# More pairs split into high and low parts, low parts shared by GpSimd and VectorE, one accumulator bank a chunk

**Trace summary.** One profiled execution on the slowest core, in us unless ns is written; L12 is line 12 of the kernel. 1 busy time (PEld: TensorE's weight loads), 2 busy tenths in 40 slices (PEclk: granted clock), 3 DMA queues, 4 the chain that ended last, 5 costly groups with the idle time before them and its releaser, 6 DMA issues.

```text
span 1356.4 us, 13276 instructions
## 1 busy us (share of the span) xinstructions
PE 1263.3 (93%) x4028; PEld 717.9 (53%) x4028; DVE 1214.2 (90%) x1085; ACT 522.2 (38%) x685; POOL 444.7 (33%) x393
## 2 busy tenths in 40 slices
PE   0389999999999999999999999999999999999998
PEld 0245555555555555565555555555555555555555
DVE  2189999989998999989999999998999898998996
ACT  0133533444333443335344343443434353432443
POOL 6673034700545005530148103470054500100000
PEclk9999999999999999999999999999999999999999
DMA  6275666545566455556654546664556664554640
GB/s 163 56 242 175 217 222 223 158 170 178 173 217 225 166 176 196 170 185 221 216 181 156 184 155 222 223 200 136 185 172 200 225 210 162 183 188 141 221 156 0
DMA packets 116260, 245.90 MB, mean 181 GB/s; under 512 B 11314, under 2 KB 23587, under 8 KB 112260
## 3 DMA queue, kind: packets, MB, share of 16 engines
q1 hardware_dynamic: 99364, 238.40, 51.4%
q0 software_dynamic: 9984, 2.58, 2.1%
q10 hardware_dynamic: 6880, 4.53, 1.3%
HBM read 232.68 MB, written 12.78 MB: 181 GB/s over the span
## 4 chain that ended last, share of the span: by engine, by line
PE 49%; DMA 33%; issue 5%; DVE 4%; SPq 4%; POOL 3%; ACT 2%; DVEq 0%; ACTq 0%
DMA xb<-x_dram 23%; PE acc L722 20%; PE acc L705 14%; DMA x_dram<-xdup 8%; PE acc L715 5%; PE acc L718 4%; SPq L323 3%; DVE zlow L619 3%; POOL emb L373 3%; ACT xdup L460 1%; PE dup L694 1%; DVE z L613 1%; PE top L744 1%; SPq L317 1%; PE acc L726 1%
## 5 line engine op out<-in xcount | busy, mean ns | idle before, releaser
L722 PE MATMUL acc<-z,w_sb 128*128 128x512 f32 x1408 | 662.6, 596 | 5.0 <-DVE z L613 5.0
L466 ACT ACTIVATE zhigh<-zfull 128x1024 fp32r<-128x1024 f32 x256 | 270.6, 1057 | 530.4 <-DVE zfull L613 524.5
L613 DVE TENSOR_TENSOR z<-xb,h 128x1024 f32<-128x1024 f32 x384 | 459.9, 1211 | 13.6 <-ACT h L480 12.6
L722 PEld LDWEIGHTS acc<-z,w_sb 128*128 128x128 f32 x1408 | 267.0, 190 | 228.6 <-issue 202.3
L373 POOL DMA_INDIRECT emb<-in_tbl,idx x312 | 352.5, 1130 | 107.3 <-issue 100.0
L613 DVE TENSOR_TENSOR zfull<-xb,h 128x1024 f32<-128x1024 f32 x256 | 310.0, 1211 | 56.0 <-DMA xb<-x_dram 56.0
L619 DVE TENSOR_TENSOR zlow<-zfull,zhigh 128x1024 fp32r<-128x1024 f32 x256 | 322.4, 1259 | 6.6 <-ACT zhigh L466 6.5
L715 PE MATMUL acc<-zhigh,whigh 128*128 128x512 f32 x512 | 290.5, 567 | 0.0
L715 PE MATMUL acc<-zhigh,wlow 128*128 128x512 f32 x512 | 201.2, 393 | 0.0
L705 PE MATMUL acc<-z,w_sb 117*128 117x512 f32 (+1 forms) x448 | 197.9, 593 | 1.2 <-DVE z L602 1.2
L718 PE MATMUL acc<-zlow,whigh 128*128 128x512 f32 x512 | 166.7, 407 | 27.6 <-DVE zlow L619 27.3
(11 more groups left out here) (67 smaller groups left out, 392.3 us busy)
## 6 DMA issues: line engine op xcount, KB each, us to landing
xb<-x_dram SPq DMA_DIRECT2D x128, 1024.0 KB, 5.4
z<-x_dram SPq DMA_DIRECT2D x31, 1792.0 KB
xb<-x_dram SPq DMA_DIRECT2D x32, 768.0 KB, 9.9
x_dram<-xdup SPq DMA_DIRECT2D x32, 390.0 KB
xb<-x_dram SPq DMA_DIRECT2D x64, 128.0 KB, 10.5
emb<-in_tbl,idx POOLq DMA_INDIRECT x312, 3.4
w_sb<-in_w ACTq DMA_DIRECT2D x10, 128.0 KB, 5.0
xb<-in_w ACTq DMA_DIRECT2D x8, 128.0 KB, 5.1
```

The costliest lines, as they stand in the source:

```text
L466: act.activation(zhigh[:, grp.slot, :, :], zfull[:, grp.wait_slot, :, :], ACT.Copy).then_inc(high_ready, 1)
L613: dve.tensor_tensor(dst, xb[:, 2 * g:2 * g + 2, :], h[:, :].unsqueeze(1).broadcast_to([128, 2, N]), ALU.mult).then_inc(ready, 1)
L722: ins = pe.matmul(acc, w12_sb[:, WHOLE.index((layer, g)), i, :], z[:, grp.slot, i, :], start=(g == 0 and i == 0), stop=False)
```

**Starting point.**

| | us |
|---|---|
| time, median of 3 runs (1353.03 to 1356.02) | 1355.47 |
| profiled execution's own time | 1358.29 |
| its span | 1356.4 |
| TensorE busy | 1263.3 (93%) |
| VectorE busy | 1214.2 (90%) |
| ScalarE busy | 522.2 (38%) |
| GpSimd busy | 444.7 (33%) |
| VectorE waiting for xb (L613, zfull), in all | 56.0 |
| ScalarE, one evacuation of 64x512 to h (two per evacuation) / to dir | 0.650 / 0.681 |
| ScalarE, one xdup copy | 0.59 |
| VectorE, the three products of layer 0 of a chunk | 4.01 |
| VectorE, one 64x512 subtraction (L642) | 0.69 |

**Computes.**

```python
h = x                                   # x: [1024, 39, 16]
for i, (W, b) in enumerate(zip(Ws, bs)):          # three layers, L = 128
    Wr = W.reshape(F0, Fk, L)           # Fk = 39, 64, 64
    z = jnp.einsum('bfd,bgd->bfgd', x, h)
    cur = relu(jnp.einsum('bfgd,fgl->bld', z, Wr) + b[None, :, None])
    h, direct = cur[:, :64], cur[:, 64:]          # last layer: direct = cur
    outs.append(direct)
z = jnp.concatenate(outs, axis=1).sum(-1)         # [1024, 256]
h = relu(concat([z, dense_ctx]) @ W_top1 + b_top1)
y = relu(h @ W_top2 + b_top2) @ W_top3
```

**Change tried.** Each layer's ten groups are now walked in another order and have kinds: T (the odd tile and the half tile, now first), then P and V in turn, eight split pairs, then one whole pair W. In both P and V ScalarE makes zhigh. For P the full product lies in SBUF (zfull, four slots) and GpSimd subtracts; for V it lies in PSUM (zp, one slot of two banks) and VectorE subtracts. So a chunk has 16 split pairs (before 8), of which VectorE subtracts 8 and GpSimd 8. VectorE's next V product waits for the subtraction of the one before. TensorE makes the low pass of a group three groups later. The two layers and layer 0 of a chunk share one PSUM bank, and chunks alternate between two. The gathers are cut into seven parts, one after each layer; the quad of xb with the odd tile is loaded first, and the reload of z0 is put behind the last quad.

```diff
-SPLIT_GROUPS = ((2, 4, 6, 8), (2, 4, 6, 8))
-WHOLE_RING = 4
+ORDER = (9, 8, 0, 1, 2, 3, 4, 5, 6, 7)
+KINDS = ("TPVPVPVPVW", "TPVPVPVPVW")
+QUAD_ORDER = (4, 0, 1, 2, 3)
+WHOLE_RING = 2
+POOL_RING = 4
 SPLIT_RING = 4
...
-GATHER = ((0, F // 3), (F // 3, 2 * F // 3), (2 * F // 3, F))
+GATHER = (0, 5, 11, 16, 22, 27, 34, F)
+GATHERED_AHEAD = 3
 EARLY = 30
-LOW_LAG = 2
-EVACUATE0_AT = 5
-EVACUATE2_AT = 3
+VECTOR_LAG = 2
+LOW_LAG = 3
+HALF_AT = 2
...
-        zfull = sb("zfull", [128, WAITING, 2, N])
+        ztile = sb("ztile", [128, N])
+        zfull = sb("zfull", [128, POOL_RING, 2, N])
...
-        acc0 = psum("acc0", [128, N])
-        acc1 = psum("acc1", [128, N])
-        acc2 = psum("acc2", [128, N])
+        acc = psum("acc", [128, 2, N])
+        zp = psum("zp", [128, 2, N])
...
+            def low_part(grp):
+                pool.wait_ge(high_ready, grp.split)
+                wait_past(pool, low_done, grp.low_free)
+                pool.tensor_tensor(zlow[:, grp.slot, :, :], zfull[:, grp.pool_slot, :, :],
+                                   zhigh[:, grp.slot, :, :].bitcast(FP32), ALU.subtract).then_inc(pool_low, 1)
...
+                for layer in range(2):
+                    done = 0
+                    for o in range(XPAIRS):
+                        if KINDS[layer][o] != "P":
+                            continue
+                        low_part(Group(s, q, layer, o, last))
+                        if layer == 0 and done == SUM2_AT and not (first_tile(bt) and q == 0):
+                            sum_second(bt if q else bt - 1, (q - 1) % CPB, s - 1)
+                        if layer == 1 and done == SUM01_AT:
+                            sum_first(bt, q, s)
+                        done += 1
+                    gather_part(bt, q, layer)
...
+                act.wait_ge(full_ready, grp.split)
+                wait_past(act, main_done, grp.high_free)
+                wait_past(act, pool_low, grp.pool_before)
+                wait_past(act, vector_low, grp.vector_before)
+                src = zfull[:, grp.pool_slot, :, :] if grp.kind == "P" else zp[:, :, :]
+                act.activation(zhigh[:, grp.slot, :, :], src, ACT.Copy).then_inc(high_ready, 1)
+
+            def high_half(s, layer):
+
+                act.wait_ge(half_ready, 2 * s + layer + 1)
+                wait_past(act, half_done, 2 * s + layer)
+                act.activation(zlast[:, :], zp[:, 0, :], ACT.Copy).then_inc(half_high, 1)
...
+                for o in range(XPAIRS):
+                    if o == EVACUATE2_AT and not (isinstance(s, int) and s == 0):
+                        evacuate2(bt if q else bt - 1, s - 1, (q - 1) % CPB)
+                    if (0, o) in SPLIT:
+                        high_part(Group(s, q, 0, o, last))
...
+                high_half(s, 1)
+                for o in range(XPAIRS):
+                    if (1, o) in SPLIT:
+                        high_part(Group(s, q, 1, o, last))
+                    if o == EVACUATE0_AT and not last:
                         evacuate0(s, (bt, q + 1) if q < CPB - 1 else (bt + 1, 0))
+                    if o == DUP_AT and two_more(bt, q):
                         dup_copy(s + 2)
...
+            def product(h, s, grp):
+                g, wide = ORDER[grp.o], h[:, :].unsqueeze(1).broadcast_to([128, 2, N])
+                x = xb[:, 2 * g:2 * g + 2, :]
+                if grp.kind == "T":
+
+                    wait_past(dve, main_done, grp.tile_free)
+                    dve.tensor_tensor(ztile[:, :], xb[:, T1 - 2, :], h[:, :], ALU.mult).then_inc(tile_ready, 1)
+                    wait_past(dve, vector_low, len(places("V")) * s + sum(place[0] < grp.layer for place in places("V")))
+                    dve.tensor_tensor(zp[:, 0, :], xb[:, T1 - 1, :], h[:, :], ALU.mult).then_inc(half_ready, 1)
+                elif grp.kind == "P":
+                    wait_past(dve, pool_low, grp.pool_done - POOL_RING)
+                    dve.tensor_tensor(zfull[:, grp.pool_slot, :, :], x, wide, ALU.mult).then_inc(full_ready, 1)
+                elif grp.kind == "V":
+                    wait_past(dve, vector_low, grp.vector_done - 1)
+                    dve.wait_ge(half_low, 2 * s + grp.layer + 1)
+                    dve.tensor_tensor(zp[:, :, :], x, wide, ALU.mult).then_inc(full_ready, 1)
                 else:
+                    wait_past(dve, main_done, grp.slot_free)
+                    dve.tensor_tensor(z[:, grp.slot, :, :], x, wide, ALU.mult).then_inc(whole_ready, 1)
 
             def low_part(grp):
...
+                dve.wait_ge(high_ready, grp.split)
+                wait_past(dve, low_done, grp.low_free)
+                dve.tensor_tensor(zlow[:, grp.slot, :, :], zp[:, :, :],
+                                  zhigh[:, grp.slot, :, :].bitcast(FP32), ALU.subtract).then_inc(vector_low, 1)
+
+            def low_half(s, layer):
+
+                dve.wait_ge(half_high, 2 * s + layer + 1)
+                dve.tensor_tensor(zlast[H:128, :], zp[H:128, 0, :], zlast[H:128, :].bitcast(FP32),
+                                  ALU.subtract).then_inc(half_low, 1)
+
+            def products(h, s, q, layer, last):
+
+                waiting = None
+                for o in range(XPAIRS):
+                    if layer == 0 and o % 2 == 0:
+                        k = QUAD_ORDER[o // 2]
+                        dve.wait_ge(xb_in[k], 16 * (3 if k == QUADS - 1 else 1) * (s + 1))
+                    grp = Group(s, q, layer, o, last)
+                    if waiting and grp.kind == "V":
+                        low_part(waiting)
+                        waiting = None
+                    product(h, s, grp)
+                    if o == 1:
+                        low_half(s, layer)
+                    if waiting and o >= waiting.o + VECTOR_LAG:
+                        low_part(waiting)
+                        waiting = None
+                    if grp.kind == "V":
+                        waiting = grp
+                if waiting:
+                    low_part(waiting)
...
+                    k = SPLIT.index((grp.layer, grp.o))
+                    pe.wait_ge(high_ready, grp.split)
                     for i in range(2):
                         for part in (whigh, wlow):
+                            ins = pe.matmul(bank, part[:, k, i, :], zhigh[:, grp.slot, i, :], start=False, stop=False)
+                ins.then_inc(main_done, 1)
+
+            def low_pass(bank, grp):
...
+            def layer12(bt, s, q, layer, last, between):
+                bank = acc[:, q % 2, :]
+                for o in range(XPAIRS):
+                    main_part(bank, s, Group(s, q, layer, o, last))
+                    if o == HALF_AT:
+                        half_pass(bank, s, layer)
+                    if (layer, o - LOW_LAG) in SPLIT:
+                        low_pass(bank, Group(s, q, layer, o - LOW_LAG, last))
+                    between(o)
+                for o in range(XPAIRS - LOW_LAG, XPAIRS):
+                    if (layer, o) in SPLIT:
+                        low_pass(bank, Group(s, q, layer, o, last))
```

More of the change, by code:

```diff
@@ L41, with places @@
 TAIL_ROW = STEP * (T1 - 1) % F
-SPLIT_GROUPS = ((2, 4, 6, 8), (2, 4, 6, 8))
-WHOLE_RING = 4
-SPLIT_RING = 4
-SPLIT = tuple((layer, g) for layer in range(2) for g in SPLIT_GROUPS[layer])
-WHOLE = tuple((layer, g) for layer in range(2) for g in range(XPAIRS) if (layer, g) not in SPLIT)
-WAITING = 4
+ORDER = (9, 8, 0, 1, 2, 3, 4, 5, 6, 7)
[3 more added lines that the diff above has]
+POOL_RING = 4
+SPLIT_RING = 4
+def places(kinds):
+    return tuple((layer, o) for layer in range(2) for o in range(XPAIRS) if KINDS[layer][o] in kinds)
+SPLIT = places("PV")
+WHOLE = places("W")
+LAST_SPLIT = tuple(max(o for layer_, o in SPLIT if layer_ == layer) for layer in range(2))
+SPLITS = tuple(sum(place[0] == layer for place in SPLIT) for layer in range(2))
 K_TOP = 272
@@ L194, in build, with mains @@
         block = ctx.enter_context(nc.Block())
-        def zi(s, phase, g, last=False):
+        def mains(s, phase, g, last=False):
             off = {"L1": 0, "L0": XPAIRS, "L2": XPAIRS if last else XPAIRS + G0}[phase]
[L200 to L207, removed]
@@ L208, in build, with lows, __init__ @@
-        rank = [sum(k == kinds[i] for k in kinds[:i]) for i in range(len(kinds))]
-        place = {(kinds[i], rank[i]): i for i in range(len(kinds))}
+            return G0 + GROUPS * s + off + g + 1
+        def lows(s, layer):
+            return len(SPLIT) * s + (SPLITS[0] if layer == 0 else len(SPLIT))
         class Group:
-            def __init__(self, s, q, phase, g, last=False, first=False):
+            def __init__(self, s, q, layer, o, last=False):
+                self.layer, self.o, self.kind = layer, o, KINDS[layer][o]
@@ L216, in __init__ @@
                 ref = s if isinstance(s, int) else CPB + q
[L217 to L222, removed]
-                lap = 0 if isinstance(s, int) else s - ref
-                per = kinds[G0:G0 + GROUPS].count(kinds[i])
```

(192 more changed lines are left out.)

105 lines of the change are left out of this document (44 added, 61 removed).

**After the run.** New time over old: 1.116, so slower.

The kernel after takes 1511.75 us (median of 4 runs, 1509.82 to 1514.71), the one before 1354.71 in the same job: a ratio of 1.116, 95% interval 1.114 to 1.119. That is slower by 157 us, where 38 were forecast.

What follows compares the result with a forecast made beforehand. VectorE was to take over from TensorE as the bound, at 41.5 us a chunk instead of 40: 1.5 us more, 32 times, about 45 us, less a little for removed xb waits, gives 1393 us, range 1325 to 1430.

Steps and rivals of the forecast that it cites:

- 41.5 us a chunk against 40 before: VectorE's chunk: 37.2 us of operations plus waits of 1.4, 1.0, 1.1 and about 0.8; before, TensorE bound it at 40.
- the saving on TensorE: Eight more split pairs, 1.38 us each instead of 1.72, save TensorE 2.7 us a chunk, down to about 36.5.
- 37.2 us by the forecast: VectorE's work in a chunk: products and subtractions 29.4, odd and half products 2.4, half subtractions 1.4, layer 0 4.0.
- The burst of work on ScalarE between the last zhighs of layer 2: ScalarE evacuates h and dir (2.0 us) and copies xdup (0.6) there; VectorE loses 1.1 us a chunk.
- the 2.4 us forecast: VectorE's waits from one zp slot: 1.4 us a chunk for ScalarE, 1.0 for V products following subtractions without overlap.
- 0.8 us meant for copies and top layers: Embedding copies and top layers add about 0.8 us to VectorE's average chunk.
- 32 times 1.5 us: Whole kernel: each of 32 chunks takes 1.5 us more, about 45 us, less a little for removed xb waits.
- low parts queued behind gathers: GpSimd comes close at 37 to 38 us a chunk, in an order that puts low parts behind gathers.

**Why the direction was right and the size was wrong.**

**What was right: who sets the pace.** The forecast was that VectorE, whose subtractions stay at eight a chunk, takes over from TensorE, at 41.5 us a chunk against 40 before. The plain chunk measured 41.53. With VectorE's subtractions cut to 64 columns the kernel took 1388.02 us instead of 1511.75; with GpSimd's cut in the same way it still took 1496.85. So VectorE's chain sets the pace, and the saving on TensorE lies off the path: it could run a chunk in about 36.5 us by the forecast, and the kernel does run one in 36.2 once VectorE is relieved, with TensorE busy throughout.

**That the plain chunk came out at 41.5 is partly luck.** The 40 and the 41.5 of the forecast are means over all chunks, and 41.53 is the chunk without any rare event, which took 38.3 to 39.0 before; the mean chunk of the loop measured 45.5. The steps inside were partly wrong too. VectorE's operations add up to 37.2 us by the forecast. The burst of work on ScalarE between the last zhighs of layer 2 was priced at 1.1 and cost 1.34: with the evacuation put in pieces, layer 2 fell from 18.86 to 17.52 us and the kernel by 30.1 us. But it reached VectorE by another way than foreseen: the late zhigh kept TensorE from a low pass, and VectorE's last subtraction waited for the zlow slot (1.32 us, ended by TensorE), not for its own zhigh. The wait for h2 between the layers (1.02 to 1.12 us a chunk) had no term. It isn't hidden under layer 0, since TensorE ends layer 1 some 3.6 us after VectorE's last subtraction. The single slot of zp costs less than the 2.4 us forecast: dependent steps of 1.26 us (subtraction to product) and 1.18 outside the loop (P product to subtraction) instead of 1.13 make it about 1.4, with some 0.6 more around the half tile. The errors cancelled, and 0.8 us meant for copies and top layers went into a chunk that has neither.

**What failed: the step from the chunk to the kernel, 32 times 1.5 us.** The mean chunk of the loop takes 5.5 us more than before, not 1.5. The rare events of a batch tile stood in the sum only as "embedding copies and top layers: about 0.8" us a chunk, priced as work, and the loop's jump had no term. What was left out is the late gather and the loop:

- The late gather, 44.7 us. The seven parts end just before the third chunk, whose layer 1 needs all 39 fields for the embedding copies. ScalarE waits about 5 us for the landing (4.92 in one that the trace shows), VectorE and its one slot wait with it, and that layer takes 28.5 to 29.6 us instead of 22.7 to 23.1. With the gathers ending one layer earlier the kernel took 1467.08 us. The forecast had seen low parts queued behind gathers, on GpSimd, and missed ScalarE behind the last gather. By that run the copies themselves cost 0.5 us in the layer, and the wait with what follows it the rest. Not all of this is the landing: after the stop the granted clock fell from 1.00 to 0.66 for 10 us and VectorE waited 1.70 us for TensorE, a share that no run takes apart; and 6.5 of the 44.7 us are one layer in which GpSimd stood for 7.75 us between two gathers.
- The loop, 35.3 us. Each of four jumps back costs VectorE about 5.1 us with no releaser, and in the loop instructions are fetched by DMA in every pass, ten packets in 160 us, three of them within 10 us around the jump, where the kernel before, with the same loop, has none between 440 and 920 us. With the loop written out the kernel took 1476.49 us. By the Trainium skill, "Runtime: NRT & Kernel Launch", section "Instruction fetch mechanics", a taken branch whose target is no longer held forces a fetch before execution can go on; the trace agrees: waits of 4.97 to 5.13 us at the four jumps, none there when written out. The other 15 us of the 35 are 0.76 us a chunk that the loop adds to plain steps; whether the kernel before pays such a part too was not tried.

**The account.** The kernel before took 1354.71 us beside the kernel after, and 1358.1 in the two later jobs of the edited kernels, so the parts below hold to some 3 us. Of 154 us between 1511.75 and 1358.1, the loop and the late gather together are 82.4 (both repaired: 1429.37 us), the evacuation in one piece 30.1 (1399.26 us), and 41.2 remain. At that point a batch tile takes 164.2 us against some 160.5 before, which is 30 of the 41.2 us; where the rest stands was not looked for. VectorE's plain chunk is then 22.67 + 17.52 = 40.2 us against 38.3 to 39.0 before; it holds 37.2 of work, 1.0 of waiting for h2, and 2.0 of dependent steps and of the steps around the half tile. This last split is read from the trace and was not isolated by a run: giving V's product two SBUF slots, which would have priced the single slot, lengthened its subtraction from 1.224 to 1.974 us and the kernel to 1562.24 us.

**The main cause**, then, is in two parts. 82.4 of the 154 us are the last gather that lands too late (44.7 alone) and the loop (35.3 alone), at whose jump VectorE stands for 5.1 us and which adds 0.76 us to each chunk. The other 71.3 are in the main the chunk: the change took work from TensorE and none from VectorE, which was busy for 151.12 us in 160 already, and let the lateness of ScalarE and TensorE reach it. For the evacuation in one piece that is shown (30.1 us); that the single slot is what lets the rest through is argued from the trace.

**What to carry to other kernels.**

Before work is moved off the busiest engine, add up the next busiest: if it keeps all its work, the most there is to win is the gap between the two, and a buffer that shrinks to one slot can spend it. A sum over the average chunk must be followed by one over the rare events: where does the last piece of a prefetch land, and who stands behind its consumer in the same instruction stream? And when a loop body grows, look for instruction fetches in the loop and for waits with no releaser at its jump. After a long wait look at the granted clock too: a stop can cost more than its own length.

**What the runs showed of the hardware.**

A VectorE subtraction with both operands in SBUF and a GpSimd subtraction block each other: 1.224 us became 1.974 on average, 4.99 in the case shown and 8.03 in the longest, and GpSimd's 2.393 became 2.782. The same VectorE operation with one operand in PSUM is not touched (1.21 to 1.23 us beside a running GpSimd subtraction). The Trainium skill, "GPSIMD Engine Reference", section "1. Specifications", says the same: the SBUF interfaces are shared with VectorE, with contention where a VectorE instruction has two SBUF inputs. The gathers show it as well: with VectorE's second operand out of SBUF their mean fell from 1.130 to 0.950 us in the kernel after, and with it back in SBUF it was 1.053; the cause of that last pair was not tested alone.

The jump back of the loop over batch tiles cost VectorE 5.1 us each time in the kernel after and nothing visible in the kernel before, which fetched no instructions between 440 and 920 us. That the size of the body makes the difference is likely, but no run changed the size alone.

The granted TensorE clock went down to the lower level (1.2 GHz) for a while behind each of the 12 long stops of the kernel after, in which VectorE stood for some 5 to 6.6 us (0.66 over the 10 us after one of them, 0.57 over the 8 us after another). With both kinds of stop repaired it was full from 100 to 1300 us.
